# Two reorderings in a graph attention layer: GpSimd's mid-step pause while ranking, and VectorE's weighting while attending

## What was changed

While ranking, GpSimd's wait in the middle of step s asks for the slots of step s+1 to be finished (count s+2), not those of step s+2 (count s+3); the guard for the last steps follows. In attention VectorE weights step s-2 right behind the scans of step s-1, and all eight adds of step s-4 come after it; before, six of the adds stood ahead of the weighting and two behind it.

```diff
@@ rank, gpsimd step
                 for t in range(G):
-                    if t == G // 2 and not until(k, v, 4) and inside(k, v, 3):
-                        pool.wait_ge(slots_ready, s + 3)
+                    if t == G // 2 and not until(k, v, 4) and inside(k, v, 2):
+                        pool.wait_ge(slots_ready, s + 2)
                         pool.sem_inc(c["carrier"], 1)
@@ attend, vector step
                 if inside(*ago1):
                     scans(*ago1)
-                for t in range(6):
-                    if adds:
-                        add(bucket, *ago4, t)
                 if inside(*ago2):
                     weigh(*ago2)
-                for t in range(6, G):
+                for t in range(G):
                     if adds:
                         add(bucket, *ago4, t)
                 if own:
```

## The program it belongs to

```python
q, k, v = ((x @ w.T + b).reshape(n, 8, 16) for w, b in ((q_w, q_b), (k_w, k_b), (v_w, v_b)))
row, col = src, dst                                   # edges come sorted by dst, grouped here by src
scores = einsum('ehd,ehd->eh', q[row], k[col]) / 4 + edge_attr @ eb_w.T + eb_b
e = exp(scores - segment_max(scores, row)[row])
attn = e / (segment_sum(e, row)[row] + 1e-10)
out = segment_sum(attn[..., None] * v[col], row).reshape(n, 128) @ out_w.T + out_b
return layernorm(x + out)
```

## Where the time went without the edit

| | before |
| --- | --- |
| time, median of 3 runs | 2617.32 us (2616.66 to 2618.45) |
| the profiled execution: time, span | 2617.93 us, 2616.2 us |
| busy PE / DVE / ACT / POOL | 1864.2 / 1625.1 / 1621.6 / 1774.4 us |
| ranking: start of the first scatter, end of the last | 195.17 us to 1275.76 us |
| attention: start of the first gather, end of the last | 1285.41 us to 2419.17 us |
| granted TensorE clock, 200 to 1100 us and 1300 to 2350 us | 0.83 and 0.74 |

### Profiler output for the unedited kernel

The page is one execution under the profiler, slowest core; times in us unless marked ns, Lnnn a source line. Parts: engine busy times, 40 slices in busy tenths (PEclk is TensorE's granted clock), DMA queues, the critical chain, the costliest instruction groups (busy, mean ns, idle before and its releaser), DMA issues. The chain is left out here.

```text
span 2616.2 us, 58442 instructions
## 1 busy us (share of the span) xinstructions
PE 1864.2 (71%) x14649; PEld 1508.2 (58%) x14650; DVE 1625.1 (62%) x4834; ACT 1621.6 (62%) x3682; POOL 1774.4 (68%) x1799
## 2 busy tenths in 40 slices
PE   4657777677776677766177778888888888887315
PEld 4645555555555555555156666666767767666314
DVE  6534445544455444554068788788787887886756
ACT  8976677776777767775146656656666566565204
POOL 2006777777777777777677777777777777777355
PEclk9998888888888888888566777777777777886555
DMA  4022333333333333331144444444444444446303
GB/s 189 0 67 86 88 100 97 92 88 88 99 94 96 88 88 98 93 98 42 43 108 109 109 109 109 110 109 109 109 110 109 109 109 110 110 109 93 69 18 96
DMA packets 161592, 245.56 MB, mean 94 GB/s; under 512 B 44655, under 2 KB 104989, under 8 KB 161275
## 3 DMA queue, kind: packets, MB, share of 16 engines
q0 software_dynamic: 70528, 133.75, 21.1%
q1 hardware_dynamic: 84502, 107.97, 14.5%
q10 hardware_dynamic: 6509, 3.20, 0.4%
HBM read 216.08 MB, written 28.70 MB: 94 GB/s over the span
## 5 line engine op out<-in xcount | busy, mean ns | idle before, releaser
L1078 POOL DMA_INDIRECT attend_kv<-kv_rows,attend_rec x880 | 861.8, 979 | 281.6 <-issue 267.8
L682 POOL DMA_INDIRECT sorted_records<-rank_record,rank_row x832 | 803.8, 966 | 315.9 <-issue 247.6
L1139 PE MATMUL attend_sum_ps<-attend_wv,attend_hot 128*128 128x136 f32 x1760 | 390.1, 407 | 82.2 <-ACT attend_piece L1245 46.9
L1139 PEld LDWEIGHTS attend_sum_ps<-attend_wv,attend_hot 128*128 128x128 f32 x1760 | 363.3, 303 | 96.7 <-issue 96.5
L1107 PE MATMUL attend_q_ps<-q,attend_hot_t 128*128 x2640 | 354.3, 245 | 65.3 <-DVE attend_prod L1294 54.7
L870 DVE TENSOR_TENSOR rank_before<-rank_same_ps,below 128x512 bf16<-128x512 f32 x208 | 134.0, 686 | 373.8 <-PE rank_same_ps L728 373.8
L1107 PEld LDWEIGHTS attend_q_ps<-q,attend_hot_t 128*128 128x128 bf16 x2640 | 253.8, 99 | 161.3 <-issue 88.6
L1294 DVE TENSOR_TENSOR attend_prod<-attend_q_ps,attend_kv 128x512 f32<-128x512 f32 x220 | 142.2, 688 | 233.5 <-DMA attend_kv<-kv_rows,attend_rec 233.5
L1222 ACT CAST attend_hot<-attend_hot_b 128x1024 f32<-128x1024 bf16 x110 | 222.1, 2019 | 94.3 <-DVE attend_hot_b L1351 82.8
L771 PE MATMUL rank_project_ps<-w_kvq,rank_x_t 128*128 128x256 f32 x100 | 61.0, 714 | 289.7 <-ACT rank_x_t L826 289.7
L800 ACT ACTIVATE rank_off<-iota_r,neg_lo 128x128 bf16<-128x128 bf16 x832 | 254.8, 394 | 13.9 <-DVE rank_record L947 13.8
(11 more groups left out here) (273 smaller groups left out, 4188.6 us busy)
## 6 DMA issues: line engine op xcount, KB each, us to landing
rank_edges<-in_edge_attr SPq DMA_DIRECT2D x103, 512.0 KB
rank_lo_rows<-lo_by_tile SPq DMA_DIRECT2D x104, 256.0 KB, 3.6
attend_kv<-kv_rows,attend_rec POOLq DMA_INDIRECT x880
sorted_records<-rank_record,rank_row POOLq DMA_INDIRECT x832, 2.1
sorted_records<-prepare_blank POOLq DMA_DIRECT2D x8, 888.0 KB, 11.1
attend_rec<-sorted_records SPq DMA_DIRECT2D x110, 64.0 KB
merge_rows<-prepare_zero POOLq DMA_DIRECT2D x2, 1800.0 KB, 23.4
kv_rows<-rank_kv_out SPq DMA_DIRECT2D x49, 64.0 KB
```

The lines of the kernel that those rows point to most:

```text
L682: pool.indirect_dma_start(rec_dram[:, :], bass.IndirectOffsetOnAxis(ap=row[:, v, t:t + 1], axis=0), record[:, v, t, :], None).then_inc(sca ...
L1078: pool.indirect_dma_start(kv[:, v, t, :], None, kv_dram[:, :], bass.IndirectOffsetOnAxis(ap=rec[:, v, t, H + 2:H + 3], axis=0)).then_inc(k ...
L1139: mm = pe.matmul(sum_ps[:, bank, i * W:(i + 1) * W], hot[:, u, t, :], wv[:, v % 4, t, :], start=True, stop=True)
```

## On the chip

The edit cost 3.2% of the run time.

The changed kernel took 2700.36 us (median of 8, 2692.82 to 2703.63) against 2615.67 us for the kernel before, run beside it (median of 8): a ratio of 1.0319, interval 1.0306 to 1.0331. It is 3.2% slower, where 2607 us were forecast.

| | before | after | difference |
| --- | --- | --- | --- |
| start of the first gather | 1285.41 us | 1274.87 us | -10.5 us |
| first gather's start to last gather's end | 1133.75 us | 1224.08 us | +90.3 us |
| last gather's end to the end of the span | 197.04 us | 201.50 us | +4.5 us |

A forecast was written before the change was run, and what follows sets the result against it. GpSimd's indirect DMAs were taken to bound both stages. Ranking -10.1 us, moved weighting -1 us and drain +1 us sum to about -10 us, giving 2607 us, range 2598 to 2613.

The forecast's parts named there:

- Ranking: End of ranking: the wait one step nearer leaves 44 scatters, not 52, behind the last pause; 8 x 1.26 = 10.1 us gained.
- the term for moving the weighting: Attention: a moved weighting may miss the gather it lengthens or hit another; 0 to 11 us gained, counted as 1 us.
- The statement that moving the weighting frees nothing: Attention: GpSimd issues back to back, 979 ns and about 0.3 us of issue each, so an earlier weighting frees nothing.
- The way to the other side: Attention: later adds hold back ScalarE's copies and TensorE's sums, so GpSimd waits for weightings: 19 us, 2626 us; slower 0.04.
- The drain: End of attention: the adds wait behind the weighting for ScalarE's exponentials, 1 us more.

## Looking back

### Why the prediction was wrong

**The main cause.** GpSimd's 880 gathers, one after another, set the pace of attention, and in the changed order VectorE's second running-maximum scan (0.42 us) and its weighting (1.19 us) run without a gap. Both read two tensors from SBUF, the on-chip memory of the kernel's tiles, and none from PSUM, where TensorE's results stand. A gather that starts in the scan isn't let in between them and ends 0.83 us after the weighting: 2.20 us and not 0.95. Counted over the trace this struck in most of the 110 steps (94 gathers over 1.8 us, 3 before), and the 880 gathers took 955.1 us and not 861.8, which is 93.3 us. With one 0.30 us add, which reads one input from PSUM, put back between scan and weighting the kernel took 2614.53 us; with the order left as changed but the weighting's exponentials read from PSUM it took 2597.05 us. The change took 2700.36 us, the kernel before 2615.67 us beside it and 2619.77 us beside the other two.

**Ranking, right.** The forecast was that a pause one step nearer leaves eight scatters less to drain, 8 x 1.26 = 10.1 us. Ranking ended 10.5 us earlier, with 44 scatters left and not 52, and with only the pause moved the kernel took 2609.62 us against 2619.77 us.

**The step that failed** is the term for moving the weighting. The prediction saw a gather of 1.09 us under the end of the weighting, took from it a gain of 0 to 0.1 us a step, and counted -1 us in all; measured, the stretch from the first gather to the last grew by 90.3 us. Two things were wrong in that step. The 0.14 us by which that gather was late was read as the size of the effect. It was what remained of the hold, since that gather had started 0.28 us before the weighting's end (1808.42 against 1808.70); the size is set by where in the hold a gather starts, up to the hold's length. And the prediction looked at which gather the weighting would meet, but not at what would stand in front of it. In the kernel before, a gather was already 0.12 us late because it started in the second scan (1805.79, 1.07 us); the six adds behind the scan ended that hold. Taking them away joined two holds into one of 1.53 us (1855.24 to 1856.77). The gather that falls into the scan in the old order falls into it in the new one too: 100 gathers started in the second scan in each of the two traces. VectorE's step begins when the last gather has landed, so the gathers come up at nearly the same places of its step, here 3.4 us after its first instruction, the products, in both orders (1805.79 - 1802.38; 1855.40 - 1852.02). The added 1.25 us was therefore not chance but came back in nearly every step.

The trace of the kernel before already held the answer. In the first steps of attention no adds are due yet, so the weighting follows the scan directly even in the old order:

```profile
1320.22 0.42 DVE L1317 TENSOR_TENSOR_SCAN attend_seg_max<-attend_reset,attend_run_max 64x128 f32<-64x128 f32 x1
1320.48 2.09 POOL L1078 DMA_INDIRECT attend_kv<-kv_rows,attend_rec  x1 [0.30 <-issue]
1320.56 1.19 DVE L1323 TENSOR_TENSOR attend_wv<-attend_kv,attend_wv 128x1024 f32<-128x1024 f32 x1
```

This gather and one of 2.05 us a step later are two of the three over 1.8 us before.

The Trainium skill bears the mechanism out: "SBUF — State Buffer", section "Who interferes with whom", says that a VectorE instruction with two SBUF inputs contends with a GpSimd instruction that reads SBUF, and one with at most one SBUF input doesn't, outside VectorE's two-port modes. This trace agrees: 2.20 us behind a weighting with two SBUF inputs, 1.09 us, no more than the scan's share, with one. The same section of the Trainium skill reports a probe in which a `tensor_tensor` did not stall a DMA, and infers as the reason that descriptor generation needs only the write interface, which a `tensor_tensor` leaves free. Here a `tensor_tensor` does hold the gathers, which take their row numbers from SBUF, and the measurement decides.

**The statement that moving the weighting frees nothing, since gathers go out back to back.** Right in that GpSimd waited for nothing that an earlier weighting supplies. But back to back says only that there are no waits; what lengthens the gathers themselves is on the path in full, and what shortens them is gained. The trace before held 28.2 us of such holds (21.2 behind weightings, 7.0 behind scans alone). With the weighting's exponentials in PSUM the gathers took 848.0 us, against 863.7 us with only the pause in ranking moved, and the kernel took 12.6 us less (2597.05 against 2609.62).

**The way to the other side** was named as the adds coming too late for ScalarE and TensorE, so that GpSimd waits for weightings, with 2626 us. The side was right and the mechanism wrong: GpSimd waited 1.5 us in all for a weighting, and with one add put back ahead of the weighting and seven still late the loss was gone.

**The drain.** 1 us was expected from adds that wait behind the weighting for ScalarE's exponentials. From the last gather to the end the changed kernel took 4.5 us longer. In the trace VectorE's weighting waits there for the exponentials 3.3 us instead of 0.6, which is 2.7 us of it; the other 1.8 us were not separated.

### What to carry to other kernels

When GpSimd's indirect DMAs set the pace, go through VectorE's instructions in order and mark those with two SBUF inputs. Here a run of them without a gap was one long hold, and one add that reads PSUM, put between them, was worth about 86 us (2614.53 against 2700.36). Read the pacing engine's mean duration beside its median and its longest: a mean above the median (979 against 946 ns here) can be a stall that hides inside busy time and shows in no list of waits. Look up the longest ones and what ran beside them. Moving one operand to PSUM removed the weighting's hold without a change of order.

### What the runs showed of the hardware

- A gather that starts in a scan or weighting with two SBUF inputs, with more than about 0.2 us of it still to run, ends 0.82 us (median) after the weighting or 0.76 us (median) after the scan; undisturbed it takes 0.95 us. An estimate from these: it runs some 0.13 to 0.19 us before it is stopped.
- A gather already waiting under one such instruction isn't served before the next, if that one starts ahead of the first one's end (1855.58 against 1855.66); an add of 0.30 us with a PSUM input in between was enough in 94 of 94 cases.
- A scan (f32), a multiplication (f32) and the one-hot comparison (bf16), all with two SBUF inputs, hold gathers. The adds and the products, with one input in PSUM and one in SBUF, and the reductions, with one input, were not seen to hold any: 220 gathers that started in products and reductions of the changed kernel took at most 0.96 us.
- VectorE loses little by it. The weighting took 1.19 us with a gather waiting and 1.22 us before. Where a gather started within 0.05 us of the second scan's start, the gather went through in 0.95 us and the scan was the one that grew, in the changed kernel from 0.42 to as much as 0.49 us (scan at 1866.61, gather at 1866.65).
